# A fused tokenizer, attention and expert layer on one core: mask applied to the reciprocal row sum by a one-operand operation, VectorE and ScalarE reordered in the attention loop, batch 0 woven into the position products

**Profile.** The page is one execution under the profiler, slowest core; times in us unless marked ns, Lnnn a source line. Parts: engine busy times, 40 slices in busy tenths (PEclk is TensorE's granted clock), DMA queues, the critical chain, the costliest instruction groups (busy, mean ns, idle before and its releaser), DMA issues.

```text
span 1233.6 us, 21417 instructions
## 1 busy us (share of the span) xinstructions
PE 1078.1 (87%) x7576; PEld 1026.7 (83%) x7576; DVE 967.7 (78%) x2029; ACT 603.4 (49%) x1227; POOL 626.3 (51%) x892
## 2 busy tenths in 40 slices
PE   7996489888888788888888878889999999999998
PEld 6895378777787777777777878789999999999998
DVE  3535668888788888888888886678888888888885
ACT  3432134444444443444444434566667666676653
POOL 1501545656666656566666564565444453445532
PEclk9998679999999998999989999989999999999999
DMA  6234112212222122221221222050303303033100
GB/s 191 120 119 153 50 56 58 74 56 68 65 58 75 56 67 66 56 73 60 66 67 55 68 65 74 20 154 27 98 23 98 101 28 98 23 98 93 35 17 33
DMA packets 72750, 88.18 MB, mean 71 GB/s; under 512 B 29732, under 2 KB 57076, under 8 KB 72644
## 3 DMA queue, kind: packets, MB, share of 16 engines
q1 hardware_dynamic: 71012, 86.29, 22.6%
q10 hardware_dynamic: 1632, 0.53, 0.2%
HBM read 65.69 MB, written 21.11 MB: 70 GB/s over the span
## 4 chain that ended last, share of the span: by engine, by line
PE 52%; DVE 29%; issue 12%; ACT 5%; DMA 1%; POOL 1%; SPq 0%; DVEq 0%; ACTq 0%; POOLq 0%
PE ps L1842 24%; PE ps L2367 16%; DVE smax L1477 7%; DVE buf L1462 6%; PE ps L1835 4%; DVE PT_lo L1648 4%; PE ps L1927 2%; DVE Z L1486 2%; DVE vf L1429 2%; DVE st L1489 2%; DVE vf L1432 2%; PE ps L1861 1%; PE ps L1876 1%; ACT buf L981 1%; DVE V L1449 1%
## 5 line engine op out<-in xcount | busy, mean ns | idle before, releaser
L1927 PE MATMUL ps<-V,PT_hi 128*128 128x256 f32 (+1 forms) x1296 | 251.8, 294 | 11.6 <-DVE PT_lo L1648 9.9
L1927 PEld LDWEIGHTS ps<-V,PT_hi 128*128 128x128 f32 (+1 forms) x1296 | 205.4, 192 | 16.5 <-DVE PT_lo L1648 10.7
L981 ACT ACTIVATE buf<-buf,smax 128x1101 f32<-128x1101 f32 (+1 forms) x72 | 87.5, 1215 | 241.1 <-DVE smax L1462 241.1
L1927 PE MATMUL ps<-V,PT_lo 128*128 128x256 f32 (+3 forms) x648 | 187.5, 289 | 0.0
L2367 PE MATMUL ps<-w_hi,h_hi 128*128 128x256 f32 (+1 forms) x576 | 166.4, 289 | 1.5 <-DVE h_lo L1714 1.2
L813 POOL TENSOR_TENSOR buf<-buf,R 128x1024 f32<-128x1024 f32 (+1 forms) x72 | 162.6, 2259 | 1.6
L2367 PE MATMUL ps<-w_hi,h_lo 128*128 128x256 f32 (+1 forms) x576 | 161.6, 281 | 0.0
L2367 PE MATMUL ps<-w_lo,h_hi 128*128 128x256 f32 (+1 forms) x576 | 161.2, 280 | 0.0
L1267 ACT ACTIVATE gel<-ps,b_sb 128x384 f32<-128x384 f32 (+1 forms) x192 | 106.2, 553 | 102.9 <-PE ps L1842 84.2
L1714 DVE TENSOR_TENSOR h_lo<-gel,h_hi 128x384 fp32r<-128x384 f32 (+1 forms) x192 | 123.2, 685 | 26.2 <-ACT h_hi L1270 26.1
L1842 PE MATMUL ps<-K,Q 114*128 114x368 f32 (+1 forms) x648 | 134.5, 354 | 8.3 <-DVE Q L1419 8.1
(11 more groups left out here) (329 smaller groups left out, 2706.4 us busy)
## 6 DMA issues: line engine op xcount, KB each, us to landing
buf<-pp SPq DMA_DIRECT2D x64, 512.0 KB, 3.3
w_raw<-in_L_ffn_W SPq DMA_DIRECT2D x31, 512.0 KB, 5.4
out<-yb SPq DMA_DIRECT2D x64, 128.0 KB, 1.7
pp<-Z SPq DMA_DIRECT2D x12, 512.0 KB, 2.6
pp<-Z SPq DMA_DIRECT2D x8, 308.0 KB, 2.2
buf<-pp SPq DMA_DIRECT2D x64, 38.5 KB, 3.3
buf<-pp SPq DMA_DIRECT2D x8, 308.0 KB
b_raw<-in_L_ffn_b SPq DMA_DIRECT2D x16, 128.0 KB, 5.9
```

What stands on the lines that cost most here:

```text
L981: act.activation(buf[0:r, t % 3, 0:S], buf[0:r, t % 3, 0:S], ACT.Exp, bias=smax[0:r, j, 0:1], scale=-1.0, accum_out=smax[0:r, j, 1:2]).the ...
L1927: m = pe.matmul(ps[0:r, OB, 0:D], PT[0:kr, kt, 0:r], v_at(lo, b, kt, kr), start=(n == 0), stop=(n == 3 * NT - 1))
```

**Starting point.**

| what | before |
|---|---|
| time, median of 3 runs (lowest to highest) | 1236.79 us (1235.5 to 1240.65) |
| the profiled execution's own time, and its span | 1235.28 us, 1233.6 us |
| busy over the span: PE, PEld, DVE, ACT, POOL | 87%, 83%, 78%, 49%, 51% |
| mean granted TensorE clock | 0.963 |
| chain that ended last, by engine | PE 52%, DVE 29%, issue 12%, ACT 5% |
| of it, DVE `smax` L1477 (`mask_sum`) | 7% |
| of it, DVE `buf` L1462 (`shift`) | 6% |
| first exponential starts (chain) | 158.78 us |
| last `finish` of the loop, DVE `Z` L1486 (chain) | 795.71 us |

**Task.**

```python
h = concatenate([patches @ W.T + b + pos, txt], axis=1)          # 8 x 1101 x 256
h = h + attn(layernorm(h))
h = h + ffn(layernorm(h))          # 2 of 8 experts, chosen per batch, then a layer norm

def attn(src):
    q, k, v = src @ Wq.T + bq, src @ Wk.T + bk, src @ Wv.T + bv
    mask = (q[:, :, 0] != 0) & (k[:, :, 0] != 0)                   # one bit per row
    prob = softmax(where(mask, q @ k.T / 16, -1e9))
    prob = where(mask, prob, 0)
    return (prob @ v) @ Wo.T + bo
```

**Modification.** In the row-sum step the product of mask and reciprocal, both 128 x 1, becomes a `tensor_scalar` whose tensor operand is the reciprocal and whose per-partition scalar is the mask. In the loop, VectorE's `shift(2)` moves ahead of `finish(0)`, `finish` is split so that its moments (`moments2`) come later, `scaled_k` moves up, and ScalarE's `high_q` moves behind the exponential. In the setup, batch 0's embedding, keys, queries and values are interleaved with pieces 8 to 25 of the position products (they stood behind piece 20 and later), on PSUM banks 4 and 5, while what the position side computes beside the pieces goes through banks 6 and 7; the loads of the first `pp` rows and of the text keys are issued earlier; the text values and their temporaries move to buffers of their own, with the waits that go with them.

```diff
@@ mask_sum, finish (VectorE) @@
-                dve.tensor_tensor(smax[0:r, j, 3:4], mk, smax[0:r, j, 2:3], ALU.mult).then_inc(rs_done, 1)
+                dve.tensor_scalar(smax[0:r, j, 3:4], smax[0:r, j, 2:3], mk, None, ALU.mult).then_inc(rs_done, 1)
...
+            def moments2(b, c, j):
+                t = b * NT + c * TC + j
+                r = nrows(c, j)
                 dve.wait_ge(o_done, t + 1)
                 dve.bn_stats(st2[0:r, j, :], z_at(t, r)).then_inc(st2_done, 1)
...
@@ loop body (VectorE) @@
                     if j == 1:
+                        shift(b, c, 2)
                         finish(b, c, 0)
                         if has_next:
                             static_q(b + 1, c, T1)
-                        shift(b, c, 2)
+                            scaled_k(b + 1, c, T0)
+                        moments2(b, c, 0)
                         if has_next:
-                            scaled_k(b + 1, c, T0)
                             low_q(b + 1, c, T1)
                             low_k(b + 1, c)
                         finish(b, c, 1)
+                        moments2(b, c, 1)
...
@@ loop body (ScalarE) @@
                     if j == 1 and has_next:
                         copy_rstd(b + 1, c, AUX)
-                        high_q(b + 1, c, T1)
                     if j < TC - 1:
                         exp_tile(b, c, j + 1)
                     elif more:
                         exp_tile(*nxt(b, c), 0)
                     if j == 1 and has_next:
+                        high_q(b + 1, c, T1)
                         high_k(b + 1, c)
@@ setup (TensorE) @@
+            embed(0, 0, 4)
+            embed(0, 1, 4, D)
+            embed(0, 2, 5)
             pos_txt(2)
...
+            pos_txt(4)
+            pe.wait_ge(h_done, 2)
+            spread_rstd(0, 0, 4)
...
+            pos_txt(5)
+            pe.wait_ge(h_done, 3)
+            keys(0, 0, 5)
+            pe.wait_ge(r_done, 1)
+            queries(0, 0, 4)
+            pos_txt(6)
...
+            values(0, 0, 0, 5)
+            txt_txt(0)
+            pe.wait_ge(q_lo, 1)
+            values(0, 0, 1, 4)
+            pe.wait_ge(v_sum, 1)
+            values(0, 0, 2, 5)
+            txt_pos(1)
...
-            pe.wait_ge(tv_f, 5)
-            for j, bank in enumerate((4, 5, 6)):
-                embed(0, j, bank)
-            txt_pos(3)
-            spread_rstd(0, 0, 7)
-            pe.wait_ge(h_done, 2)
-            keys(0, 0, 4)
-            queries(0, 0, 5)
...
@@ loads (SyncE) @@
+            load_pairs(0)
+            load_pairs(1)
+            write_piece(17)
+            sp.wait_ge(kq_out, 16 * 8)
+            load_text(0)
+            for n in range(18, 22):
                 write_piece(n)
...
-            for t in range(3):
-                load_pairs(t)
-            sp.wait_ge(kq_out, 16 * 8)
-            sp.wait_ge(tv_out[0], 96)
-            sp.wait_ge(tv_out[1], 64)
-            load_text(0)
```

More of the change, by code:

```diff
@@ L62 @@
 PIECES = 2 * NIT + 2 * NXT
+SPARE = 96
 NG1 = SIDE // 4
@@ L137, in build @@
         tnm = sb("tnm", [P, NXT], F32, wl)
+        spare = sb("spare", [P, SPARE], F32, wl)
+        mk5 = sb("mk5", [P, NXT], F32, wl)
+        tqk = sb("tqk", [P, 2], F32, wl)
+        WV_hi = sb("WV_hi", [P, DH, VW], F32R, wl)
+        WV_lo = sb("WV_lo", [P, DH, VW], F32R, wl)
         wl.close()
@@ L245, in build @@
         s_ready = sem("s_ready")
+        kq_in = sem("kq_in")
         o_ready = sem("o_ready")
-        kq_in = sem("kq_in")
         vt_in = sem("vt_in")
@@ L250, in build @@
         kq_out = sem("kq_out")
+        g_lo = sem("g_lo")
         tv_mask = sem("tv_mask")
@@ L519, in tv_at, with tvf_at @@
         def tv_at(k, lo, r):
-            return Z_r[0:r, 2 * (k % 2) + lo, :]
+            return Z_r[0:r, (4 + k % 4) * NT + 6 + lo, :]
+        def tvf_at(k, r):
+            t = (4 + k % 4) * NT + 4
+            return Z[0:r, t:t + 2, :].rearrange("p t d -> p (t d)")[:, 0:VW]
         TOP_AT = 9
@@ L600, in load_text, with load_text_v, write_kt @@
                                  ).then_inc(kq_in, 16)
+            def load_text_v(b):
+                rows = slice(b * NTXT, (b + 1) * NTXT)
+                if b:
+                    sp.wait_ge(o_ready, (b - 1) * NT)
+                for lo in range(2):
                     sp.dma_start(v_at(lo, b, NT - 1, NTXT).bitcast(F32), vt[lo, rows, :]).then_inc(vt_in, 16)
-            for n in range(11):
-                write_piece(n)
-            for i in range(4):
+            def write_kt(i):
                 sp.wait_ge(kt_lo, i + 1)
@@ L609, in _ @@
                     sp.dma_start(kq[2 * (i // 2) + lo, :, cols], kt_at(i, lo).bitcast(F32)).then_inc(kq_out, 16)
-            for n in range(11, 18):
+            for n in range(11):
+                write_piece(n)
+            write_kt(0)
+            write_kt(1)
+            write_piece(11)
+            write_piece(12)
+            write_kt(2)
+            write_kt(3)
+            for n in range(13, 17):
+                write_piece(n)
+            sp.wait_ge(st_out[0], 16 * 6)
+            sp.wait_ge(st_out[1], 16 * 5)
+            sp.wait_ge(st_out[2], 16 * 5)
+            sp.wait_ge(g_lo, 8)
+            load_pairs(0)
[4 more added lines that the diff above has]
+            for n in range(18, 22):
                 write_piece(n)
             write_text(0)
-            write_piece(18)
-            write_piece(19)
+            write_piece(22)
             write_text(1)
-            write_piece(20)
+            write_piece(23)
             write_text(2)
+            write_piece(24)
             write_text(3)
-            write_piece(21)
             write_text(4)
@@ L625, in _ @@
                 sp.dma_start(mt[full * P:NTX, :], mk5[0:NTX - full * P, full:full + 1]).then_inc(mk_out, 16)
-                sp.wait_ge(mk_out, 32)
-                sp.dma_start(maskt[0:NTXT, :], mt.rearrange("(b p) o -> p (b o)", p=NTXT)).then_inc(mk_out, 16)
-            sp.wait_ge(st_out[0], 16 * 6)
-            sp.wait_ge(st_out[1], 16 * 5)
-            sp.wait_ge(st_out[2], 16 * 5)
-            for t in range(3):
-                load_pairs(t)
-            sp.wait_ge(kq_out, 16 * 8)
-            sp.wait_ge(tv_out[0], 96)
-            sp.wait_ge(tv_out[1], 64)
-            load_text(0)
-            for n in range(22, PIECES):
-                write_piece(n)
+            write_piece(25)
+            sp.wait_ge(mk_out, 32)
+            load_pairs(2)
+            sp.wait_ge(tv_out[0], 32)
+            sp.wait_ge(tv_out[1], 32 * (NXT - 1))
+            load_text_v(0)
+            with nc.allow_non_contiguous_dma("a mask of 616 tokens, once"):
+                sp.dma_start(maskt[0:NTXT, :], mt.rearrange("(b p) o -> p (b o)", p=NTXT)).then_inc(mk_out, 16)
             for s in range(3):
@@ L644, in _ @@
                     load_text(t // NT + 1)
+                    load_text_v(t // NT + 1)
             sp.wait_ge(x2s_ready, 1)
@@ L1040, in high_tv @@
                 act.wait_ge(tv_f, k + 1)
-                if k >= 2:
-                    act.wait_ge(tv_out[k % 2], 32 * (k // 2))
-                act.activation(tv_at(k, 0, r), vf[0:r, k % TC, 0:D], ACT.Copy).then_inc(tv_hi, 1)
+                if k == 4:
+                    act.wait_ge(tv_out[0], 32)
+                act.activation(tv_at(k, 0, r), tvf_at(k, r)[:, 0:D], ACT.Copy).then_inc(tv_hi, 1)
             act.wait_ge(ld_k, 16)
@@ L1098, in _ @@
             piece(7, P, 512)
+            act.wait_ge(quarter_dve, 2)
+            act.wait_ge(quarter_act, 2)
+            stage(0, 0)
             for k, (bank, at) in enumerate(((6, 0), (6, D), (7, 0), (7, D), (4, 0))):
@@ L1107, in _ @@
             act.wait_ge(su_dve, DVE_STEP["kb_done"] + 2)
-            high_kt(0, 4, scale=qm[0:KR], bias=qb[0:KR])
-            high_kt(1, 5, scale=qm[0:KR], bias=qb[0:KR])
             piece(10, P, NTX // 2)
+            high_kt(0, 6, scale=qm[0:KR], bias=qb[0:KR])
+            high_kt(1, 7, scale=qm[0:KR], bias=qb[0:KR])
+            piece(11, P, NTX // 2)
+            high_g(2, 0, 512, (6, 7))
+            piece(12, P, NTX // 2)
+            copy_rstd(0, 0, 4)
             high_kt(2, 6, bias=kb[0:KR])
             high_kt(3, 7, bias=kb[0:KR])
-            piece(11, P, NTX // 2)
-            high_g(2, 0, 512, (4, 5))
-            piece(12, P, NTX // 2)
+            piece(13, P, NTX // 2)
+            act.wait_ge(im1_lo, 4)
+            high_q(0, 0, 4)
+            high_k(0, 0)
+            piece(14, P, NTX // 2)
             copy_VP(0, 6)
             copy_VP(1, 7)
[L1118 to L1123, removed]
             piece(15, P, NTX // 2)
-            high_g(3, 1, NTX - 512, (4, 5))
-            copy_VP(6, 6)
-            copy_VP(7, 7)
+            high_g(3, 1, NTX - 512, (6, 7))
             def txt_piece(n):
@@ L1133, in _ @@
             txt_piece(16)
+            copy_VP(2, 6)
+            copy_VP(3, 7)
             txt_piece(17)
[L1135 to L1157, removed]
             for j in range(TC):
```

(290 more changed lines are left out.)

24 lines of the change are left out of this document (9 added, 15 removed).

**After the run.** Change in run time: -7.7%.

| what | before | after |
|---|---|---|
| time, median (lowest to highest) | 1236.14 us (1234.69 to 1240.65) | 1141.77 us (1139.88 to 1144.74) |
| ratio, 95% interval | | 0.923 (0.920 to 0.926) |
| span of the profiled execution | 1233.6 us | 1138.2 us |
| first exponential starts | 158.8 us | 140.3 us |
| last `finish` of the loop ends | 796.2 us | 700.6 us |

The time fell by 94 us in the median, and the span of the two profiled executions by 95. Of these 95 us the loop gave 77, the time ahead of it 18, the feed-forward stage nothing.

A forecast was written before the change was run, and what follows sets the result against it. With neither engine full, engines taking turns along a cycle that includes VectorE's mask_sum were taken to bound the loop, with TensorE's 523 us as floor. 1236.8 - 53 (loop) - 17 (setup) = 1167 us, range 1136 to 1200.

The forecast's parts named there:

- The cause: Loop, VectorE's mask_sum: the two-operand 128x1 product lies on the cycle, averages 1262 ns and waits for GpSimd's product of two SBUF tensors.
- The reason given for the one-operand form: VectorE's one-operand TENSOR_SCALAR L1442 took 160 ns on average in 14 occurrences, so this form was taken not to wait.
- the loop, 53 us forecast: Loop: TensorE's share rises from 83% to about 91%, so the loop takes 523 / 0.91 = 575 us, 53 less.
- 85 us off the chain: Loop, mask product: at 0.16 us each, the 71 instructions fall from 96.8 to 11.4 us; not all comes through.
- a floor from the busy share: Loop: TensorE's 523 busy us, some at a lower clock, stay as the floor; waits for ScalarE and shift remain.
- The earlier shift(2) is part of how that share is reached: Loop, VectorE: moving shift(2) earlier helps TensorE's share reach about 91%; no size of its own was given.
- The setup, 17 us forecast: Setup: the woven work saves 17 us, counted as half, since the weave has waits and other work still precedes the loop.
- half of the best case (36 us): Setup: woven work from the 56 us stretch fits in about 20 us at full clock, at best 36 less; half counted.
- The feed-forward stage unchanged: Feed-forward stage, after the loop: its time stays the same, adding nothing to the forecast gain.

**Why the prediction was right, and which term was too small.**

**The cause was right.** The prediction said that the 128x1 product of mask and reciprocal on VectorE stood on the loop's cycle and waited for GpSimd, and that a one-operand form wouldn't. The main cause of the gain is this one instruction form. With it alone changed in the kernel before, the time went from 1236.1 to 1160.6 us, 75.5 of the 94 us. With it alone undone in the changed kernel, 59 of them were lost (1201.0 us). That GpSimd is what it waited for is seen in the kernel before, where 46 of the 72 products began inside GpSimd's 128x1024 product and all 46 ended with it, within 0.02 us. It was shown by changing only GpSimd's product into a one-operand instruction: the untouched mask product fell from 1.93 to 0.95 us in the median.

**The reason given for the one-operand form was weak, and there luck helped.** The prediction took it that the form doesn't wait from a 128x6 `tensor_scalar` of 160 ns. In that trace, no run of this line had more than 0.02 us in common with any GpSimd instruction, so it could not show this. The changed kernel does: the new mask product took 0.20 us in all 72 cases, 47 of them beside GpSimd's product (0.16 us was forecast). That a one-operand form is never held does not follow. With GpSimd's instruction in its one-operand form, a `tensor_scalar` of the usual 0.17 us took 0.65 and ended less than 0.1 us after GpSimd's, one case in 24. VectorE, then GpSimd:

```profile
151.92 0.65 DVE L1442 TENSOR_SCALAR qk<-vf 128x4 f32<-128x4 f32 x1
```

```profile
146.93 5.57 POOL L813 TENSOR_SCALAR buf<-buf 128x1024 f32<-128x1024 f32 x2
```

The Trainium skill, "SBUF — State Buffer", section "🔬 SBUF: two separate sides", gives the mechanism: a VectorE operation with two SBUF inputs and a GpSimd operation that reads SBUF contend for one exclusive lock, and whichever comes second is blocked for the whole of the other. The kernel before agrees (the product of 2.22 us ended 0.02 us after GpSimd's of 2.38). The kernel with GpSimd's one-operand form doesn't: there VectorE's product ended 1.05 us into an instruction of 2.8, and the measurement decides.

**The term that missed: the loop, 53 us forecast, 77 measured.** The step was "if TensorE's share rises from 83% to about 91%, the loop takes 523 / 0.91 = 575 us". The share was nearly right (92%). The floor under it was not, and of the 24 us that were missed about 7 are the share's and 17 the floor's. The prediction took TensorE's 523 busy us as fixed; over the full loop they were 531.6 before and 516.0 after, for the same matmuls at the same mean clock of 0.96. So the two readings of one profile, 85 us off the chain and a floor from the busy share, were 32 us apart, and the chain was the better one: of 82.4 us taken out of the product alone, 75.3 came off the loop (91%). With GpSimd's instruction changed instead, 52.8 us came off for 50.2, but at a higher clock (0.98 for 0.96), which may hold up to about 13 of them. Almost nothing stood in for the wait: idle time of the transposes behind the exponential fell from 58.9 to 3.0 us, and what other two-SBUF-operand operations lost to GpSimd was a few us (the value sums' second step, 27.9 to 31.4 us in the loop with the mask product alone changed). Why busy time fell by 15 us is not settled here. The clock is not the reason: TensorE had 47.5 us at the lower level of 1.2 GHz in the loop before and 48.9 after. What fits is the number of TensorE's pauses of over 0.05 us, 94 before and 39 after: the 15.5 us are 0.28 us for each that went, about the length of one matmul record (284 ns for a transpose). That is a sum, not a test.

**"The earlier shift(2) is part of how that share is reached" was wrong.** With the one-operand product alone, in the old order, TensorE's share of the loop was 92% already (517.5 of 562.1 us). With the new order added the kernel took 1159.7 us, against 1160.6 without it. The order seems to help only where the two-operand product still waits: with the old form in the changed kernel, the loop took 621.4 us, against 637.4 in the kernel before. It costs something of its own: `low_k`, the step for the low parts of the keys, with two SBUF operands, takes a median of 1174 ns, before 618. In 22 of its 24 cases it now runs beside GpSimd's 128x1024 product; in the kernel before it did in one.

**The setup, 17 us forecast, 18 measured.** The prediction counted half of the best case (36 us) because of the waits in the weave. Half is 18 and not 17, and no row gave the half, so that it came so close is partly luck. The kernel with mask and order changed but the old setup took 17.9 us more than the full change, and the first exponential came 18.3 us later. TensorE stayed nearly full from 60 to 100 us (38.6 of 40), then it was busy 29.4 of 40.3 us at clock 0.84, where it had been 28.0 of 56.8 at 0.70.

**The feed-forward stage unchanged** held: 437.4 and 437.6 us.

The total of 1141.8 us lay inside the range of 1136 to 1200, near its lower end, 25 us below the likeliest case of 1167; 24 of them are the loop's.

**What to carry to other kernels.**

A tiny VectorE instruction with a long or scattered duration can be a wait in disguise: compare its minimum with its median (here 0.15 and 1.93 us), and look at what GpSimd ran beside it. If the chain of waits says that it is on the path, most of it can be gain (here 91%). Be careful with a cap from the busy time of an engine that isn't full, since that time can move too (here by 15 us). A per-row factor multiplied by another per-row factor needs only one tensor operand; here the other form cost 0.05 us where nothing ran beside it.

**What the runs showed of the hardware.**

A two-SBUF-operand instruction on VectorE can be held over several GpSimd instructions in a row, not only over one. VectorE and then GpSimd at the end of the setup, kernel before:

```profile
146.62 7.25 DVE L1411 SCALAR_TENSOR_TENSOR K<-Kf,kb,K 114x256 fp32r<-114x256 f32 x1 [0.57 <-ACT K L964]
```

```profile
146.97 4.63 POOL L813 TENSOR_TENSOR buf<-buf,R 128x1024 f32<-128x1024 f32 x2
151.54 0.10 POOL L861 MEMSET K<- 114x2 f32 x1
151.60 1.99 POOL L813 TENSOR_TENSOR buf<-buf,R 128x1024 f32<-128x1024 f32 x1
```

This `low_k` takes 0.48 us at its shortest. Here it took 7.25 and ended only after three back-to-back products. It holds up the first scores in the changed kernel as well:

```profile
130.12 5.31 DVE L1436 SCALAR_TENSOR_TENSOR K<-Kf,kb,K 114x256 fp32r<-114x256 f32 x1
135.79 0.65 PE L1889 MATMUL ps<-K,Q 114*128 114x368 f32 x1 [6.30 <-DVE K L1436]
```

In the kernel before with GpSimd's instruction in its one-operand form, the longest `low_k` was 1.17 us, and the first exponential came at 152.0 us in place of 158.8.

The `tensor_scalar` with a per-partition scalar took 200 to 207 ns, the `tensor_tensor` of the same size 146 to 153 where it didn't wait: the form that is slower by itself is the faster one here.
